# Two-layer graph network: the node transposes are issued after the first half's one-hot sums

### What does this kernel compute?

```python
def _edgeconv(x, src, dst, wa, ba, g, be, rm, rv, wb, bb):
    x_i = x[dst]
    x_j = x[src]
    m = jnp.concatenate([x_i, x_j - x_i], axis=-1)
    m = jax.nn.relu(m @ wa.T + ba)
    m = (m - rm) * (g * jax.lax.rsqrt(rv + BN_EPS)) + be
    m = m @ wb.T + bb
    return jax.ops.segment_sum(m, dst, num_segments=x.shape[0])
...
h = _edgeconv(x, src, dst, w1a, b1a, g1, be1, rm1, rv1, w1b, b1b)
h = jax.nn.relu(h)
h = h / jnp.maximum(jnp.linalg.norm(h, axis=-1, keepdims=True), NORM_EPS)
return _edgeconv(h, src, dst, w2a, b2a, g2, be2, rm2, rv2, w2b, b2b)
...
x = _layernorm(x + _L0_gnn_ref(...), axis=-1)
```

### Which lines change?

On TensorE the turning of a step's rows is cut in two; the node part now stands between the first half's `node_products` and `first_products`. On ScalarE the rounding of the nodes follows the square root (layer 0) or the second part of the normalising (layer 1). On VectorE the remainders follow the search operation and the column copy (layer 0), or the variances and the column copy (layer 1). The operations themselves and their sizes are the same.

```diff
--- before.py
+++ after.py
@@ -507,12 +507,15 @@
             for L in layers:
                 n = L.n
 
-                def turn(i, slot):
+                def turn_edges(i, slot):
 
                     pe.wait_ge(L["rows_gathered"][slot], slot_loads(i, slot) * 4)
                     for k in range(4):
                         last = nc.tensor.transpose(ps_g[:, k * SLOTS:(k + 1) * SLOTS], gathered[:, slot, k, :], ident[:])
                     last.then_inc(L["gt_ps"], 1)
+
+                def turn_nodes(i, slot):
+
                     pe.wait_ge(L["x_loaded"][slot], slot_loads(i, slot))
                     for s in range(HALVES):
                         for t in range(TILES):
@@ -571,13 +574,15 @@
                     last.then_inc(L["z_ps"][s], 1)
 
                 def step(i, slot):
-                    turn(i + 1, 1 - slot)
+                    turn_edges(i + 1, 1 - slot)
                     node_products(i, slot, 0)
+                    turn_nodes(i + 1, 1 - slot)
                     first_products(i + 1, 1 - slot)
                     message_products(i + 1, 1 - slot)
                     node_products(i, slot, 1)
 
-                turn(0, 0)
+                turn_edges(0, 0)
+                turn_nodes(0, 0)
                 first_products(0, 0)
                 message_products(0, 0)
                 if n == 0:
@@ -631,10 +636,13 @@
                 n = L.n
                 bias = cols[:, n, 0:1]
 
-                def turn(i, slot):
+                def copy_edges(i, slot):
 
                     act.wait_ge(L["gt_ps"], i + 1)
                     nc.scalar.activation(g_t[:, slot, :], ps_g[:], ACT.Copy).then_inc(L["gt_made"], 1)
+
+                def round_nodes(i, slot):
+
                     for s in range(HALVES):
                         act.wait_ge(L["xt_ps"], i * HALVES + s + 1)
                         nc.scalar.activation(x_part[:, slot, 0, s * SUB:(s + 1) * SUB], ps_x[:, s, 0:SUB],
@@ -680,13 +688,14 @@
                         last.then_inc(L["out_begun" if part == 1 else "out_made"], 1)
 
                 def step(i, slot):
-                    turn(i + 1, 1 - slot)
+                    copy_edges(i + 1, 1 - slot)
+                    if n == 0 and exists(i, 1):
+                        root_of(i - 1, 1 - slot)
+                    elif n == 1 and exists(i, 2):
+                        normalise(i - 2, slot, 1)
+                    round_nodes(i + 1, 1 - slot)
                     if n == 0:
-                        if exists(i, 1):
-                            root_of(i - 1, 1 - slot)
                         relu_out(i, slot, 0)
-                    elif exists(i, 2):
-                        normalise(i - 2, slot, 1)
                     relu_messages(i + 1, 1 - slot)
                     if n == 1 and exists(i, 2):
                         normalise(i - 2, slot, 2)
@@ -698,7 +707,8 @@
                     elif exists(i, 1):
                         normalise(i - 1, 1 - slot, 0)
 
-                turn(0, 0)
+                copy_edges(0, 0)
+                round_nodes(0, 0)
                 relu_messages(0, 0)
                 relu_nodes(0, 0)
                 over_steps(act, step, unrolled=2 + 2 * n)
@@ -992,26 +1002,26 @@
                             floor(i - 1, 1 - slot)
                         else:
                             residual(i - 1, 1 - slot, 1)
-                    turn(i + 1, 1 - slot)
                     if n == 0:
-                        if exists(i, 1):
-                            inverse_root(i - 1, 1 - slot)
-                        place(i + 1, 1 - slot)
-                        if exists(i, 1):
-                            normalise(i - 1, 1 - slot)
                         if finding and slot == 0:
                             take_max(finding, i - found_by(finding - 1))
                         if finding and slot == 1:
                             take_out(finding, i - 1 - found_by(finding - 1))
+                        place(i + 1, 1 - slot)
+                        turn(i + 1, 1 - slot)
+                        if exists(i, 1):
+                            inverse_root(i - 1, 1 - slot)
+                            normalise(i - 1, 1 - slot)
                         square_sums(i, slot, 0)
                         messages(i + 1, 1 - slot)
                     else:
                         if exists(i, 1):
                             variances(i - 1, 1 - slot)
+                        place(i + 1, 1 - slot)
+                        turn(i + 1, 1 - slot)
                         residual(i, slot, 0)
                         if exists(i, 1):
                             inverse_root(i - 1, 1 - slot)
-                        place(i + 1, 1 - slot)
                         if exists(i, 1):
                             shift_of(i - 1, 1 - slot)
                         messages(i + 1, 1 - slot)
```

### What does the profiler show before the change?

The page is one execution under the profiler, slowest core; times in us unless marked ns, Lnnn a source line. Parts: engine busy times, 40 slices in busy tenths (PEclk is TensorE's granted clock), DMA queues, the critical chain, the costliest instruction groups (busy, mean ns, idle before and its releaser), DMA issues.

```text
span 1714.5 us, 47976 instructions
## 1 busy us (share of the span) xinstructions
PE 1583.3 (92%) x14455; PEld 1503.0 (88%) x14455; DVE 1537.7 (90%) x6604; ACT 1235.8 (72%) x2893; POOL 1045.4 (61%) x1095
## 2 busy tenths in 40 slices
PE   0079999999999999999987999999999999999995
PEld 0069999899999999999987999999999999999995
DVE  5989999999998888888886999999999999999996
ACT  1036666666666666666665888888888888888886
POOL 6366666666666666666636665666566666666661
PEclk9999999999999999999998999999999999999998
DMA  4135555555555555555546877778787778777874
GB/s 96 21 94 176 178 176 178 159 174 178 176 169 168 177 173 172 176 177 176 178 131 180 246 237 242 241 240 243 237 245 238 244 238 242 242 239 241 243 240 141
DMA packets 216389, 330.87 MB, mean 193 GB/s; under 512 B 30446, under 2 KB 198640, under 8 KB 216359
## 3 DMA queue, kind: packets, MB, share of 16 engines
q1 hardware_dynamic: 181671, 259.50, 47.3%
q0 software_dynamic: 34688, 71.06, 16.4%
HBM read 227.42 MB, written 103.02 MB: 193 GB/s over the span
## 4 chain that ended last, share of the span: by engine, by line
PE 75%; DVE 16%; issue 4%; DMA 2%; ACT 1%; POOL 1%; SPq 1%; DVEq 1%; POOLq 0%
PE ps_z L560 17%; PE ps_u L536 13%; PE ps_z L567 12%; PE ps_x L519 8%; PE ps_e L527 6%; PE ps_g L514 6%; PE ps_e L547 6%; PE ps_e L528 5%; DVE squares L932 3%; DVE packed L844 2%; DVE largest L838 2%; PE ps_e L544 2%; DVE x_part L905 1%; DVE onehot L913 1%; DMA all_next_i<-in_dst_dram 1%
## 5 line engine op out<-in xcount | busy, mean ns | idle before, releaser
L435 POOL DMA_INDIRECT gathered<-in_x_dram,edge_idx x524 | 510.1, 974 | 310.0 <-PE ps_g L514 149.7
L435 POOL DMA_INDIRECT gathered<-h_dram,edge_idx x524 | 495.0, 945 | 306.0 <-PE ps_g L514 146.2
L560 PE MATMUL ps_z<-wp,act_t 128*128 128x128 f32 x3144 | 437.9, 276 | 0.2
L560 PEld LDWEIGHTS ps_z<-wp,act_t 128*128 128x128 f32 x3144 | 393.6, 192 | 0.8 <-ACT act_t L655 0.8
L536 PE MATMUL ps_u<-x_part,wl_part 128*128 128x384 f32 x1572 | 369.4, 370 | 5.1 <-DVE x_part L905 5.1
L567 PE MATMUL ps_z<-msg_part,onehot 128*128 128x128 bf16 x4716 | 349.5, 220 | 0.1
L677 ACT ACTIVATE y_out<-y_sum,shift,rinv 128x128 f32<-128x128 f32 x786 | 344.2, 494 | 0.9 <-DVE shift L984 0.9
L567 PEld LDWEIGHTS ps_z<-msg_part,onehot 128*128 128x128 bf16 x4716 | 308.6, 98 | 6.7 <-issue 0.4
L536 PEld LDWEIGHTS ps_u<-x_part,wl_part 128*128 128x128 f32 x1572 | 283.8, 190 | 19.6 <-DVE x_part L905 6.0
L905 DVE TENSOR_TENSOR x_part<-ps_x,x_part 128x384 fp32r<-128x384 f32 x524 | 265.8, 549 | 17.7 <-ACT x_part L640 17.5
L653 ACT ACTIVATE msg_part<-ps_e 128x256 bf16<-128x256 f32 x262 | 100.4, 383 | 191.6 <-PE ps_e L547 191.6
(11 more groups left out here) (126 smaller groups left out, 2148.0 us busy)
## 6 DMA issues: line engine op xcount, KB each, us to landing
x_in<-in_x_dram SPq DMA_DIRECT2D x131, 384.0 KB
h_dram<-y_out SPq DMA_DIRECT2D x131, 384.0 KB, 2.5
x_in<-h_dram SPq DMA_DIRECT2D x131, 384.0 KB
res_in<-in_x_dram SPq DMA_DIRECT2D x131, 384.0 KB
out_dram<-y_out SPq DMA_DIRECT2D x131, 384.0 KB
gathered<-in_x_dram,edge_idx POOLq DMA_INDIRECT x524
gathered<-h_dram,edge_idx POOLq DMA_INDIRECT x524
all_src_i<-in_src_dram SPq DMA_DIRECT2D x1, 488.3 KB
```

Source lines behind the costliest of these rows:

```text
L435: nc.gpsimd.indirect_dma_start(out=gathered[:, slot, k, :], out_offset=None, in_=IN[L.n], in_offset=bass.IndirectOffsetOnAxis(ap=edge_idx[ ...
L560: nc.tensor.matmul(ps_z[0:PN, s, t * C:(t + 1) * C], act_t[:, slot, at:at + PN], wp[:, n, :], start=(t == 0), stop=False)
```

### How long did it take before?

| | before |
|---|---|
| time, median of 3 runs | 1716.62 us (1716.49 to 1716.78) |
| the profiled execution | 1716.41 us, span 1714.5 us |
| TensorE matmuls busy | 1583.3 us, 92% |
| VectorE busy | 1537.7 us, 90% |
| ScalarE busy | 1235.8 us, 72% |
| GpSimd busy | 1045.4 us, 61% |
| chain that ended last | PE 75%, DVE 16%, issue 4%, DMA 2% |
| mean granted TensorE clock | 0.99 |

### What did the forecast say?

The prediction took TensorE to bound both layers, with 262 steps x 0 us of added work and 2 us allowed for layer 0's search steps: 1716.6 + 2 = about 1718.5 us, range 1709 to 1731 us.

### Faster or slower?

New time over old: 1.0231, so slower.

The changed kernel takes 1756.02 us (median of 6 runs, 1754.6 to 1756.31) against 1716.14 us for the kernel before in the same session: ratio 1.0231, 95% interval 1.0218 to 1.0244, so 40 us slower. The profiled execution took 1754.6 us, with a span of 1752.7 us.

A forecast was written before the change was run, and what follows sets the result against it.

The forecast's parts named there:

- TensorE bounds the kernel and no work is added, so the sum starts at zero: Both layers: TensorE bounds, a layer 1 step takes 5.98 us; nothing added or removed, so 262 steps x 0 us.
- the remainders arrive 0.3 us early: Layer 1, VectorE: remainders run from about 1205.5 to 1206.5; node products want them at 1206.3 and 1206.8, about 0.3 us later.
- slack is checked one wait at a time: Layer 1: only slack can change; one-hot sums and remainders each compared with their own times, about 0.3 us left for each.
- 0.3 us is left for the one-hot sums: Layer 1, TensorE: sums start 0.66 us earlier, at 1203.87; last message part ready at 1203.56, about 0.3 us left.
- layer 0's search steps cost 2 us: Layer 0: a 0.9 to 1.2 us search precedes the remainders in 64 steps; 0.03 us allowed in each, 2 us in all.
- the edge products lose 0.05 us behind the turns: TensorE, faster side: edge products lose their 0.05 us excess after bf16 sums; 262 x 0.05 = 13 us, 1704 us; faster: 0.21.
- varying VectorE durations are the way to a clearly slower kernel: Varying durations eat the 0.3 us in many steps; 0.04 us a step is 10 us, 1727 us; slower by over 0.2%: 0.33.

### Why was the prediction wrong?

The prediction said 1718.5 us (1709 to 1731), with a chance of 0.46 for less than 0.2% either way; the kernel took 1756.0 us, 40 us more than before. The main cause: in layer 1 VectorE now does the variances and the column copy ahead of the remainders that TensorE's node products wait for. That closed a loop of about 6.2 us through VectorE, TensorE and ScalarE where TensorE alone needs 5.98, and over 130 steps it cost 32.2 us. With TensorE's node turns put back ahead of the first half's sums and VectorE's new order kept, the step stayed at 6.243 us; with the column copy put ahead of the variances alone, it fell to 6.115 us and the kernel to 1740.1 us. With half of the variances moved behind the remainders and TensorE's order put back as well, it was 5.992 us.

**That TensorE bounds the kernel and no work is added, so the sum starts at zero.** True of the kernel before. But VectorE had only about 0.2 us of idle time a step in layer 1 (25.3 us from 950 to 1670 us, in some 120 steps; 0.31 us in the step below), which the prediction never set against what the new order costs that engine. The timelines of VectorE, before and after, show the cost:

```profile
1501.01 0.17 DVE L970 RECIPROCAL rinv<-root 128x6 f32<-128x6 f32 x1
1501.10 0.13 DVE L899 COPY loc_now<-edge_loc 128x2 f32 x1
1501.22 0.17 DVE L984 SCALAR_TENSOR_TENSOR shift<-meanvar,rinv 128x6 f32<-128x6 f32 x1
1501.70 0.42 DVE L918 TENSOR_TENSOR msg_rest<-ps_e,msg_part 128x256 f32<-128x256 f32 x1 [0.31 <-ACT msg_part L653]
...
1503.76 0.68 DVE L954 BATCH_NORM_STATS2 stats<-y_sum 128x6 f32<-128x128 f32 x3
1504.36 1.01 DVE L905 TENSOR_TENSOR x_part<-ps_x,x_part 128x384 fp32r<-128x384 f32 x2
```

and in the changed kernel

```profile
1502.48 0.68 DVE L964 BATCH_NORM_STATS2 stats<-y_sum 128x6 f32<-128x128 f32 x3
1503.32 0.51 DVE L972 BATCH_NORM_AGGREGATE meanvar<-stats 128x2 f32<-128x6 f32 x6 [0.16 <-DVE stats L964]
...
1503.99 0.17 DVE L909 COPY loc_now<-edge_loc 128x2 f32 x1
1504.10 1.02 DVE L915 TENSOR_TENSOR x_part<-ps_x,x_part 128x384 fp32r<-128x384 f32 x2
...
1506.22 0.17 DVE L980 RECIPROCAL rinv<-root 128x6 f32<-128x6 f32 x1
1506.43 0.17 DVE L994 SCALAR_TENSOR_TENSOR shift<-meanvar,rinv 128x6 f32<-128x6 f32 x1
```

Before, the remainders stood between the statistics and their aggregation, and the copy between the reciprocal and the shift, so VectorE never waited for its own results. After, from statistics to the next operation it is 0.84 us instead of 0.60. The copy costs 0.11 us in its new place, while its old place gives nothing back: reciprocal to shift is 0.21 us either way. That is 0.35 us more in a step (0.24 plus 0.11), against about 0.2 us of idle time.

This alone does not make the 0.257 us by which a step grew. In the changed kernel VectorE still waited for the message part, 21.4 us in 118 steps or 0.18 us a step, so its own round was about 6.06 us (6.24 less 0.18): 0.08 us over TensorE's 5.98. The rest is the loop through TensorE, below.

That the 0.24 us is the wait for a result just made shows in a kernel that does three of the six aggregations ahead of the remainders and three behind them. There the first aggregation waits for a semaphore too, stands behind the same statistics and needs only older ones, and it started 0.60 us after they did:

```profile
1501.22 0.68 DVE L964 BATCH_NORM_STATS2 stats<-y_sum 128x6 f32<-128x128 f32 x3
1501.82 0.29 DVE L972 BATCH_NORM_AGGREGATE meanvar<-stats 128x2 f32<-128x6 f32 x3
```

The Trainium skill's page "VectorE: DVE Perf Modes", section "The DRAIN you can't avoid", reports that eight copies took the same time with a semaphore after each as with one after the last, so that the semaphore cost nothing extra there. That does not carry over to these operations: the independent remainder started 0.08 us before the statistics' recorded end (1503.76 plus 0.68, against 1504.36), the dependent aggregation 0.16 us after theirs. Here the measurement decides.

**That the remainders arrive 0.3 us early.** This is the step that failed most plainly. They came later than forecast: they started 3.08 us after the step's first edge-row transpose in the mean of layer 1's steps, where 2.9 was worked out. The operations put ahead of them were counted rightly (0.8 us; 0.78 in the changed kernel, 1303.72 to 1304.50); left out was the wait for the statistics, 0.24 us. And they were wanted sooner: the forecast took the start of the third product as the deadline, but what waits is the load of its weights, which runs ahead. In the kernel before, the loads of the six products started 0.37 us before the 1205.95 from which the products are counted:

```profile
1205.58 1.11 PEld L536 LDWEIGHTS ps_u<-x_part,wl_part 128*128 128x128 f32 x6
```

Once the first remainder is there, the last four products take 0.96 us to their end instead of two thirds of 1.05, which is 0.70. So a remainder that is there only when its product could start still costs about a quarter of a microsecond: in the step from 1204.00 of the changed kernel, where it ended at 1205.16 and the second product at 1205.21, the node products took 0.35 plus 0.96 us instead of 1.05.

The page "TensorE: Matmul & The Clock Gate" of the Trainium skill, section "Step-by-step: what each phase is for", says that the next weights load while a product runs. The trace agrees: before, the six loads above ran under the products with no wait; in the changed kernel the loads waited 0.32 us for the first remainder.

**That slack is checked one wait at a time.** The forecast compared each operand with its deadline in a step of before. But the message products stand behind the node products, VectorE's messages behind them, and the next variances and remainders behind those. A late remainder thus makes the next step's start late too, and the loop repeats every step instead of being absorbed.

**That 0.3 us is left for the one-hot sums.** It held in the changed kernel, where they waited 0.3 us in all of layer 1. It was thinner than it looked: with half of the variances moved behind the remainders the kernel still took 1741.3 us, because the late turn closes a second loop of 6.1 us through one-hot sums, turn, rounding and remainders. Only with that and TensorE's order put back as well did layer 1 return to 5.992 us a step, and the kernel to 1724.3 us.

**That layer 0's search steps cost 2 us.** The mechanism was named, the size was off: the 34 steps that hold the second half of them took 213.8 us instead of 208.3, 5.5 us, and from 330 to 520 us the loads waited for the remainders 16 times, 4.5 us in all, in every second step. The 34 steps that hold the first half lost only 1.3 us; why the halves differ stays open. With the change in layer 0 alone the kernel took 1724.1 us, 8.2 us over the kernel before.

**That the edge products lose 0.05 us behind the turns.** They do: 0.43 us instead of 0.49, and 0.49 again with TensorE's order put back. It is worth little: layer 0's steps without the search went from 5.983 to 5.972 us, and in layer 1 the loops hide it. In those steps of layer 0 the first half's one-hot sums (0.52 us after 0.50), the node turns and the node products (0.01 each) took 0.03 of the 0.05 us back, by their medians.

**That varying VectorE durations are the way to a clearly slower kernel.** The forecast gave 1727 us for it. The direction was right and the reason was not: it is no variation, but a fixed excess in every step.

### What carries over to other kernels?

When two engines are both near full, sum the loop that runs through them, dependency waits of each engine on itself included, and compare it with the bounding engine's step; a list of slacks taken from the old order misses it. Before moving a small operation, look at what it stands between: here a copy between a producer and its own consumer was free, and it cost 0.11 us in its new place. In these traces a product's operand was due when its weight load would start, not when the product would. And a wait that grew need not cost: look whether the steps that hold it got longer.

### What did the runs show of the hardware?

VectorE's aggregation of statistics that it had just made started 0.16 us after their recorded end, while an operation that didn't need them started 0.08 us before it, 0.24 us apart; an aggregation of older statistics in the same place behaved like the second. Two edge products behind the bf16 one-hot sums took 0.49 us and behind the f32 transposes 0.43 us, in the same amount of work; in layer 1 of the kernel before the two following ones took 0.43 us. TensorE's recorded busy share stayed at 92% although the kernel became 40 us longer, while the share of its weight loads fell from 88 to 85%.
